# Causal attention stage with scores computed in both orientations and row maxima carried as contraction rows

### What does this kernel compute?

```python
def _L0_attn_a_ref(x, ln_gamma, ln_beta, Wq, bq, Wk, bk, Wv, bv, Wo, bo):
    xn = (x - mu) * jax.lax.rsqrt(var + LN_EPS) * ln_gamma + ln_beta
    q, k, v = heads(xn @ Wq + bq), heads(xn @ Wk + bk), heads(xn @ Wv + bv)
    q, k = apply_rope(q), apply_rope(k)
    scores = jnp.einsum('bhid,bhjd->bhij', q, k) / jnp.sqrt(jnp.float32(D_HEAD))
    scores = scores * mask + (1.0 - mask) * -1000000000.0      # mask: lower triangle
    probs = jax.nn.softmax(scores, axis=-1)
    out = jnp.einsum('bhij,bhjd->bhid', probs, v)
    ...
    return x + out @ Wo + bo

x = x + attn_a(layernorm(x)); x = x + ffn(layernorm(x))
x = x + attn_b(layernorm(x)); x = x + ffn(layernorm(x))
```

### What does the change do?

Attention a gets a function of its own, `causal_attention`, which works in groups of four heads, four groups a sequence, 16 slots a group. For a group it makes the scores once with queries on the partitions; the mask of the diagonal block is added by a second matmul (identity times a triangle of large negative numbers) into the same PSUM region, and VectorE only takes row maxima out of PSUM. GpSimd splits the maxima of the group into three bfloat16 parts, TensorE turns them into rows, ScalarE copies them negated, and four DMAs write them as rows 96 to 98 beneath the query stack, whose partners in the key stack are ones. Then the scores are made again with keys on the partitions and 99 contraction rows, so that they come out with the maximum already subtracted; ScalarE takes the exponential out of PSUM, and GpSimd zeroes what lies beyond the diagonal. The probabilities of all queries of a key tile weigh the values in one matmul a head. The stacks are loaded a group at a time, the cosine product moves from GpSimd to VectorE, and all four projections of the first sequence come before its scores.

```diff
-SLOTS = len(Q_PARTS)
-KROWS = SLOTS * DH
-LOADS = 16 * 2 * SLOTS
+STACKED = len(Q_PARTS)
+KROWS = STACKED * DH
...
+TILE_SLOTS = 16
+SLOTS = TILE_SLOTS * (H // G)
+FIRST_PASS = (tuple((3, (j,)) for j in range(G)) + tuple((2, (j,)) for j in range(G))
+              + ((1, (0, 1)), (1, (2, 3)), (0, (0, 1)), (0, (2, 3))))
+SECOND_PASS = FIRST_PASS[0:10] + ((0, (0, 1, 2, 3)),)
+FIRST_AT = (0, 1, 3, 4, 6, 7, 8, 10, 11, 12, 14, 15)
+SECOND_AT = (0, 1, 3, 4, 6, 7, 8, 10, 11, 12, 14)
+FIRST_RING, SECOND_RING = 3, 2
+NF, NS = len(FIRST_PASS), len(SECOND_PASS)
+TOP_AT = 18
+TOP_TURN_AT = 20
+TOP_STORE_AT = 22
+SECOND_LAG = 26
+MASK_AT = (33, 38, 41, 43)
+WEIGH_AT = (35, 40, 43, 45)
+O_COPY_AT, O_TURN_AT, UNIT_AT = 46, 47, 48
+STATS_AT, APPLY_AT, SCALE_AT = (5, 11), (10, 16), (9, 15)
+USES = (("z", 0, 21), ("z", 1, 24), ("item", 0, 27), ("item", 1, 33), ("heads", 0, 37), ("heads", 1, 40),
+        ("out", 0, 43), ("out", 1, 46), ("item", 2, 49), ("item", 3, 55), ("v", 0, 59), ("v", 1, 62))
+USE_AT = {(kind, n): s for kind, n, s in USES}
...
+LOAD_AT = (48, 60, 74, 90)
...
+TOP_ROWS = KROWS + NPART
...
+        q_stack = [sb(f"q_stack{g}", [TOP_ROWS, G, L], BF16) for g in range(NG)]
+        k_stack = [sb(f"k_stack{g}", [TOP_ROWS, G, L], BF16) for g in range(NG)]
...
+        first_ps = [ps(f"first_ps{i}", [P, L]) for i in range(FIRST_RING)]
+        second_ps = [ps(f"second_ps{i}", [P, L]) for i in range(SECOND_RING)]
+        o_ps = ps("o_ps", [P, L])
+        misc, turn_ps = ps("misc", [P, L]), ps("turn_ps", [P, L])
...
+            def load_group(p, g):
+                t, h = g // 2, g % 2 * G
+                since(sp, rescored, at(p, NG * NS, (g + 1) * NS - NG * NS))
+                sp.sem_inc(dma_gate, 1)
+                for i in range(2):
+                    sp.wait_ge(parts_saved[i], at(p, 32, 16 * t + 16))
+                    sp.sem_inc(dma_gate, 1)
+                for i, (stack, order) in enumerate(((q_stack[g], Q_PARTS), (k_stack[g], K_PARTS))):
+                    for slot, part in enumerate(order):
+                        sp.dma_start(stack[DH * slot:DH * (slot + 1), :, :],
+                                     scratch[2 * t + i][part].rearrange("(h d) n -> d h n", d=DH)[:, h:h + G, :])\
+                            .then_inc(stack_loaded[g], 16)
+            def store_top(b, g):
+                sp.wait_ge(top_copied, at(b, NG, g + 1))
+                sp.sem_inc(dma_gate, 1)
+                for j in range(G):
+                    sp.dma_start(q_stack[g % NG][KROWS:TOP_ROWS, j, :], top_rows[NPART * j:NPART * (j + 1), :])\
+                        .then_inc(top_stored, 16)
...
+            def split_top(b, g):
+                now = top[:, g % 2, :, :]
+                pool.wait_ge(maxed, at(b, NG * NF, (g + 1) * NF))
+                since(pool, top_turned, at(b, NG, g))
+                pool.sem_inc(pool_gate, 1)
+                pool.tensor_copy(top_parts[:, :, :, 0], now).then_inc(top_step, 1)
+                pool.wait_ge(top_step, at(b, 3 * NG, 3 * g + 1))
+                pool.tensor_tensor(top_rest[:, :, :], now, top_parts[:, :, :, 0], ALU.subtract).then_inc(top_step, 1)
+                pool.wait_ge(top_step, at(b, 3 * NG, 3 * g + 2))
+                pool.sem_inc(pool_gate, 1)
+                pool.tensor_copy(top_parts[:, :, :, 1], top_rest[:, :, :]).then_inc(top_step, 1)
+                pool.wait_ge(top_step, at(b, 3 * NG, 3 * g + 3))
+                pool.tensor_tensor(top_parts[:, :, :, 2], top_rest[:, :, :], top_parts[:, :, :, 1], ALU.subtract)\
+                    .then_inc(top_split, 1)
+            def mask(b, g, k):
+                last = max(i for i, (c, _) in enumerate(SECOND_PASS) if c == NT - 1 - k)
+                pool.wait_ge(exps_done, at(b, NG * NS, g * NS + last + 1))
+                pool.sem_inc(pool_gate, 1)
+                pool.affine_select(out=probs[k][:, :, 0:P], in_=probs[k][:, :, 0:P], compare_op=ALU.is_ge, fill=0.0,
+                                   base=0, pattern=[[0, G], [1, P]], channel_multiplier=-1).then_inc(masked, 1)
...
+            def rope_cosine(p, i):
+                kind, t = items[i]
+                dve.wait_ge(item_biased, at(p, NI, i + 1))
+                since(dve, qk_ready, at(p, NI, i))
+                dve.scalar_tensor_tensor(out=rope_c[:, :], in0=misc[:, :], scalar=vec["b" + kind][:, t:t + 1],
+                                         in1=cos[:, :], op0=ALU.add, op1=ALU.mult).then_inc(cos_done, 1)
...
+            def row_max(b, g, i):
+                n = g * NF + i
+                c, heads = FIRST_PASS[i]
+                keys = (c + 1) * P
+                if i == 0:
+                    since(dve, top_split, at(b, NG, g - 1))
+                dve.wait_ge(scored, at(b, NG * NF, n + 1))
+                dve.tensor_reduce(out=top[:, g % 2, c, heads[0]:heads[-1] + 1],
+                                  in_=first_ps[n % FIRST_RING][:, 0:len(heads) * keys]
+                                  .rearrange("p (j k) -> p j k", k=keys), op=ALU.max, axis=AX.X).then_inc(maxed, 1)
...
+                dve.memset(k_stack[g][KROWS:TOP_ROWS, :, :], 1.0).then_inc(stacks_set, 1)
...
+            def copy_top(b, g):
+                act.wait_ge(top_turned, at(b, NG, g + 1))
+                since(act, top_stored, at(b, 16 * H, 16 * G * g))
+                act.activation(top_rows[:, :], turn_ps[0:G * NPART, :], ACT.Copy, scale=-1.0).then_inc(top_copied, 1)
+            def exps(b, g, i):
+                n = g * NS + i
+                c, heads = SECOND_PASS[i]
+                k, queries = NT - 1 - c, (c + 1) * P
+                if i == 0 or SECOND_PASS[i - 1][0] != c:
+                    since(act, pv_done, at(b, NG * NT, NT * (g - 1) + k + 1))
+                act.wait_ge(rescored, at(b, NG * NS, n + 1))
+                act.activation(probs[k][:, heads[0]:heads[-1] + 1, :],
+                               second_ps[n % SECOND_RING][:, 0:len(heads) * queries]
+                               .rearrange("p (j q) -> p j q", q=queries), ACT.Exp, scale=SCALE).then_inc(exps_done, 1)
+            def copy_o(b, g):
+                since(act, o_turned, at(b, NG, g))
+                act.wait_ge(pv_done, at(b, NG * NT, NT * (g + 1)))
+                act.activation(o_sb[:, :], o_ps[:, :], ACT.Copy).then_inc(o_copied, 1)
...
+            def score(b, g, i):
+                n = g * NF + i
+                c, heads = FIRST_PASS[i]
+                keys, out = (c + 1) * P, first_ps[n % FIRST_RING]
+                if i == 0:
+                    pe.wait_ge(stack_loaded[g], at(b, GROUP_LOADS, GROUP_LOADS))
+                since(pe, maxed, at(b, NG * NF, n - FIRST_RING + 1))
+                for e, j in enumerate(heads):
+                    pe.matmul(out[:, e * keys:(e + 1) * keys], q_stack[g][0:KROWS, j, c * P:(c + 1) * P],
+                              k_stack[g][0:KROWS, j, 0:keys], start=True, stop=False)
+                    ins = pe.matmul(out[:, (e + 1) * keys - P:(e + 1) * keys], ident_bf[:, :], later_bf[:, :],
+                                    start=False, stop=True)
+                ins.then_inc(scored, 1)
+            def turn_top(b, g):
+                since(pe, unit_done, at(b, NG, g - 2 + 1))
+                if isinstance(b, int) and b == 0 and g == 1:
+                    pe.wait_ge(top_copied, 1)
+                pe.wait_ge(top_split, at(b, NG, g + 1))
+                for t in range(NT):
+                    ins = pe.matmul(turn_ps[0:G * NPART, t * P:(t + 1) * P],
+                                    top_parts[:, t, :, :].rearrange("p j a -> p (j a)"), ident_bf[:, :],
+                                    start=True, stop=True)
+                ins.then_inc(top_turned, 1)
+            def score_again(b, g, i):
+                n = g * NS + i
+                c, heads = SECOND_PASS[i]
+                k, queries = NT - 1 - c, (c + 1) * P
+                if i == 0:
+                    pe.wait_ge(top_stored, at(b, 16 * H, 16 * G * (g + 1)))
+                since(pe, exps_done, at(b, NG * NS, n - SECOND_RING + 1))
+                for e, j in enumerate(heads):
+                    ins = pe.matmul(second_ps[n % SECOND_RING][:, e * queries:(e + 1) * queries],
+                                    k_stack[g % NG][:, j, k * P:(k + 1) * P], q_stack[g % NG][:, j, k * P:L],
+                                    start=True, stop=True)
+                ins.then_inc(rescored, 1)
+            def weigh(b, g, k):
+                if k == 0:
+                    since(pe, o_copied, at(b, NG, g))
+                    pe.wait_ge(placed, at(b, NG, g + 1))
+                pe.wait_ge(masked, at(b, NG * NT, NT * g + k + 1))
+                for j in range(G):
+                    ins = pe.matmul(o_ps[VW * j:VW * (j + 1), k * P:L], values[:, k, g % NG * G + j, :],
+                                    probs[k][:, j, :], start=(k == 0), stop=(k == NT - 1), tile_position=(0, VW * j))
+                ins.then_inc(pv_done, 1)
+            def turn_o(b, g, more):
```

(43 more changed lines are left out.)

500 lines of the change are left out of this document (added).

### What did one profiled run look like?

One profiled execution on the slowest core, in us unless ns is written; L12 is line 12 of the kernel. 1 busy time (PEld: TensorE's weight loads), 2 busy tenths in 40 slices (PEclk: granted clock), 3 DMA queues, 4 the chain that ended last, 5 costly groups with the idle time before them and its releaser, 6 DMA issues. The chain is left out here.

```text
span 4223.8 us, 98618 instructions
## 1 busy us (share of the span) xinstructions
PE 3696.7 (88%) x29218; PEld 2455.8 (58%) x29218; DVE 3511.9 (83%) x9546; ACT 2112.2 (50%) x4487; POOL 1236.1 (29%) x1017
## 2 busy tenths in 40 slices
PE   4888888888887888888599999999999997888888
PEld 2555555555554666666366666666666664666666
DVE  7888888888886998998488788888878886999997
ACT  3556656665663222222366666666666663222222
POOL 3333333333331444444211111111111111444443
PEclk8999999999998999999799999999999998999999
DMA  3453353353450111111533332333333220111111
GB/s 96 82 105 81 78 104 78 80 105 75 81 104 21 37 37 37 37 37 37 143 65 70 73 68 57 62 57 68 73 70 66 57 56 22 38 37 37 37 37 35
DMA packets 268210, 268.62 MB, mean 64 GB/s; under 512 B 23760, under 2 KB 257104, under 8 KB 267856
## 3 DMA queue, kind: packets, MB, share of 16 engines
q1 hardware_dynamic: 257616, 247.62, 27.7%
q10 hardware_dynamic: 10240, 16.79, 1.6%
HBM read 163.65 MB, written 83.89 MB: 59 GB/s over the span
## 5 line engine op out<-in xcount | busy, mean ns | idle before, releaser
L597 DVE CUSTOM_DVE_ANT_0 b_biased<-b_s_ps,b_table 128x512 f32<-128x512 f32 x1024 | 692.1, 684 | 195.7 <-PE b_s_ps L851 185.4
L745 ACT ACTIVATE b_probs<-b_t_ps 128x512 f32<-128x512 f32 x1024 | 610.4, 596 | 426.0 <-PE b_t_ps L861 426.0
L861 PE MATMUL b_t_ps<-b_flip,b_shifted 128*128 128x128 f32 x4096 | 634.9, 278 | 0.7 <-DVE b_shifted L608 0.4
L861 PEld LDWEIGHTS b_t_ps<-b_flip,b_shifted 128*128 128x128 f32 x4096 | 527.0, 144 | 117.8 <-DVE b_shifted L608 13.9
L597 DVE CUSTOM_DVE_ANT_0 a_biased<-a_s_ps,a_table 128x128 f32<-128x128 f32 (+3 forms) x1024 | 487.3, 485 | 106.7 <-PE a_s_ps L851 46.5
L745 ACT ACTIVATE a_probs<-a_t_ps 128x128 f32<-128x128 f32 (+3 forms) x1024 | 441.7, 436 | 259.0 <-PE a_t_ps L861 237.9
L861 PE MATMUL a_t_ps<-ident,a_shifted 128*128 128x128 f32 x2560 | 470.9, 283 | 101.1 <-DVE a_shifted L608 95.5
L851 PE MATMUL b_s_ps<-b_k_stack,b_q_stack 96*128 96x512 bf16 x1024 | 404.2, 396 | 76.8 <-issue 52.2
L608 DVE TENSOR_SCALAR b_shifted<-b_biased,b_top 128x512 f32<-128x512 f32 x768 | 429.1, 559 | 3.0 <-PE b_t_ps L861 3.0
L861 PEld LDWEIGHTS a_t_ps<-ident,a_shifted 128*128 128x128 f32 x2560 | 297.4, 142 | 224.1 <-DVE a_shifted L608 121.1
L1349 PE MATMUL f_down<-wd_t,f_h_t 128*128 128x256 f32 x1536 | 421.6, 433 | 5.0 <-DVE f_x_out L1224 3.4
(11 more groups left out here) (161 smaller groups left out, 6222.6 us busy)
## 6 DMA issues: line engine op xcount, KB each, us to landing
qk_parts<-a_parts SPq DMA_DIRECT2D x64, 384.0 KB, 2.7
a_q_stack<-qk_parts SPq DMA_DIRECT2D x192, 128.0 KB, 4.6
a_k_stack<-qk_parts SPq DMA_DIRECT2D x192, 128.0 KB, 4.4
qk_parts<-b_parts SPq DMA_DIRECT2D x64, 384.0 KB, 2.5
b_q_stack<-qk_parts SPq DMA_DIRECT2D x192, 128.0 KB, 4.3
b_k_stack<-qk_parts SPq DMA_DIRECT2D x192, 128.0 KB, 4.6
a_swapped<-a_plain ACTq DMA_DIRECT2D x128, 128.0 KB, 2.1
a_x_in<-in_x SPq DMA_DIRECT2D x16, 512.0 KB, 5.1
```

The costliest lines, as they stand in the source:

```text
L597: dve.tensor_tensor_reduce(out=biased[:, n % RING, 0:keys], in0=s_ps[n % RING][:, 0:keys], in1=table[:, 0 if rotary else head, first:first ...
L745: act.activation(probs[:, u % 2, m % G, 0:keys // P, :], t_ps[m % 2][:, 0:keys].rearrange("p (k q) -> p k q", q=P), ACT.Exp, scale=-1.0 if ...
L861: ins = pe.transpose(t_ps[m % 2][:, k * P:(k + 1) * P], shifted[:, m % RING, k * P:(k + 1) * P], (ident if rotary else flip)[:, :])
```

### How fast was the old version?

| what | before |
| --- | --- |
| median of 3 runs | 4226.36 us |
| profiled execution: its span | 4223.8 us |
| PE busy (share of the span) | 3696.7 us (88%) |
| PEld (weight loads) | 2455.8 us (58%) |
| DVE | 3511.9 us (83%) |
| ACT | 2112.2 us (50%) |
| POOL | 1236.1 us (29%) |
| first and last transpose of attention a begin at | 62.5 and 1310.8 us |
| HBM traffic | 163.65 MB read, 83.89 MB written |

### Faster or slower?

Run time went down by 2.8%.

The changed kernel takes 4110.34 us, the median of 4 runs (4098.39 to 4123.11), against 4224.66 us before on the same chip: 0.9724 of it, 95% interval 0.9701 to 0.9747, that is 114 us less. The profiled execution has a span of 4102.9 us, before 4223.8.

The account below looks back on a forecast made before the run. TensorE and VectorE both bound attention a before, and TensorE would stay the limit after. 184 us less over 16 sequences, some 15 us given back at start and drain, the rest unchanged: about 4055 us, range 3940 to 4150.

Parts of the forecast that it names:

- The step that failed: Attention a: TensorE goes from 67.7 to 57 us a sequence and stays the limit, VectorE at some 43 us.
- 29.4 us of transposes: TensorE in attention a: the transposes for the shift go, 470.9 / 16 = 29.4 us a sequence by the records.
- 19 us of second scores and masks: TensorE in attention a: work added a sequence, 12 us for the repeated scores and about 7 for mask matmuls.
- an idle share: TensorE in attention a: about 12% idle as before, with some waits in a group's chain, makes 57 us about 65.
- The 25.2 us taken off VectorE: VectorE in attention a: the shift that subtracts the maximum goes, 402.8 / 16 = 25.2 us a sequence.
- The 12 us for second scores and 7 for masks: TensorE a sequence: second scores at most 19.6 us, say 12 as records overlap; 64 mask matmuls of 128 columns about 7.
- the wide weighing: TensorE in attention a: weighing the values in wide matmuls saves a little; no size given.
- a gain of 184 us: Attention a: 16 sequences, each 11.5 us shorter, from 76.5 to about 65 us, make 184 us less.
- the 76.5: Attention a before the change: time between outputs of sequences, (1324.5 - 176.8) / 15 = 76.5 us.
- Start and drain: Ends of attention a: a start holding four items, not two, and a drain of 50 slots for 26 give back some 15 us.
- The slow case: TensorE sits out each group's maxima chain, 6 us for 64 groups: 384 us added, about 4440 us; slower had chance 0.07.

### Why was the prediction right in direction and too large?

**The main cause is the time taken off VectorE.** The change took the pass that subtracts the maximum (the shift) off VectorE, whose load a sequence fell from 66.6 us (384.9 of 450 us, at 77.9 us a sequence) to 42.5 (283.3 of 450, at 67.5). Without this relief the gain is gone: with VectorE time put back into the changed kernel (28.2 us a sequence on values that nothing reads, where the shift took 25.2) it took 4226.81 us, and before the change it took 4227.6 on that chip. The 3.0 us a sequence by which it exceeds the shift are 48 us in all; if each of them costs no more than its own length, at least 68 of the 116 us lost again come from VectorE time that the shift had taken before. The granted clock fell with it, from 0.97 to 0.90; what share that has, no run tells.

The relief alone is not all of it. With the shift left out of the kernel before (ScalarE's part of it too), and none of the new order put in, one execution took 4164.65 us against 4224.76: 60 of the 114 us. In the scoring a sequence took 77.9 us before, 73.8 with the relief alone, 75.5 with all of the change but the relief, and 67.5 with both. Each part by itself brings 4.1 and 2.4 us; both at once bring 10.4.

**The step that failed: that TensorE, at 57 us a sequence, stays the limit.** The prediction took 29.4 us of transposes off TensorE, put 19 us of second scores and masks on, and read the pace from what remained plus an idle share. By the records the load came out as it said, 58.1 us, and the fall of the records, 10.8 us from 68.9, is about that of the pace, 10.4. But this load does not set the pace of the changed kernel. With VectorE time put back the same matmuls ran at 75.5 us a sequence; with the 64 mask matmuls left out TensorE's records fell to 55.5 us, and a sequence took 67.35 us and not 67.53. For the kernel before the evidence is weaker. With 96 of 160 transposes left out the time rose by 65 us in one execution, at a lower granted clock, and TensorE waited 61.5 us of 500 for the shift where it had waited 41.7; but at that clock TensorE's records fell only to 67.1 us, so the run hardly lightened TensorE at all. So it is the run with the time put back that shows that TensorE's lighter work does not bring the gain without the relief of VectorE. That it has no share in the gain is not shown.

The busy shares misled here. TensorE looked as busy as VectorE, 88% against 86% of a steady window, but its records overlap far more: a mask matmul with a record of 0.22 us delayed the next one by 0.06, a transpose with 0.27 by 0.11, while on VectorE an instruction with a record of 0.41 us delayed the next one by 0.33. And TensorE's largest wait was for VectorE's shift.

**Luck in the sum.** That the time still fell inside the range is partly luck. The 25.2 us taken off VectorE stood in the working but had no price in the sum. The 12 us for second scores and 7 for masks were estimates that no row gave: by the records of the changed kernel they are 16.5 and 13.3 us a sequence, and by the distance between starts the masks are 3.8. That the total of the records still came near 57 is due to savings that the sum did not count, such as the wide weighing, 3.9 us by its records.

**Part of the shift was waiting too.** The added subtraction over 128x384 takes 0.41 us undisturbed, but 0.59 on average and up to 2.47 us. The timelines of the run with the time put back show why. On VectorE (start, duration):

```profile
522.64 0.41 DVE L1404 TENSOR_REDUCE a_top<-a_first_ps 128x2 f32<-128x256 f32 x1
522.97 2.47 DVE L1408 TENSOR_SCALAR a_extra<-a_cos,a_v_bq 128x384 f32<-128x384 f32 x1
```

And on GpSimd in the same run:

```profile
522.88 2.35 POOL L1270 TENSOR_TENSOR a_x_res<-a_res_next,a_bo_row 128x1024 f32<-128x1024 f32 x1 [1.11 <-DVE a_x_out L1430]
```

The long subtraction begins while a GpSimd addition runs and ends 0.2 us after it; three others close by, of 1.10, 0.85 and 1.48 us, also ended 0.2 us after the GpSimd instruction within which they began. The shift in the kernel before shows the same pattern: over 128x256 it averaged 0.83 us in 500 us of the scoring, more than the 0.63 over 128x512, and the undisturbed ones over 128x256 took 0.34. The row maxima read PSUM and keep to 0.68 us at 512 columns. The Trainium skill says in SBUF — State Buffer, section SBUF: two separate sides, that some VectorE operations share a pair of ports with GpSimd, and that whichever starts first holds it for its whole instruction; the timeline agrees.

**Terms that were off in size.** The prediction gave the scoring a gain of 184 us, from 76.5 us a sequence to 65. It was 165.5 us, from 77.9 to 67.5; the 76.5 was too low because it averaged over outputs that include the shorter last sequence, whose output came 50 us after the one before it. Start and drain were put at 15 us together and cost 40. The start lost 22.7 us: all four projections, their rotations and the values now come before the first score, between the steps that quantise the feed-forward weights on VectorE, whose last one ended at 72.5 us and not at 55.9. The drain lost 17.3 us. Leaving out TensorE's wait for the stored maxima gave 6.2 of them back; that the rest is the longer chain of the last group is argued, not shown. So 18.5 us less in the scoring and 25 more at the ends make most of the 55 us between 4055 and 4110.

**The slow case.** The prediction gave it a small chance that TensorE would sit out 6 us for each group's maxima, from their split to their store; that did not come: it waited 23 us in 500 for them, 0.8 us a group, and leaving the wait out brought 20 us, 12.8 of them within attention a.

**What the old order could not use.** Without the shift the kernel before gained 60 us, not 114, though VectorE was as free as after the change. TensorE then waited for normalisations, 16 a sequence, which share one PSUM bank with the projections; with 96 of 160 transposes left out too, that was 81 us of 500, and taking one cause of it away (the wait for the swapped pairs) brought 41 us more, to 4105.65 us, about the time of the changed kernel. The changed kernel normalises four times a sequence and in another bank, which it shares only with the turned maxima, and its waits for VectorE at `misc` are 1.8 us of 500. So it is shown that the relief is needed and that the old hand-offs kept a part of it back, 2.7 us a sequence for the swapped pairs; that the new hand-offs make up all of the difference, with no share for TensorE's lighter work, is not shown.

**What stays open:** what sets the 67.5 us now. Half the maxima, no mask matmuls, and no wait for the maxima each gave 0.2 to 0.4 us a sequence. Without the mask matmuls, and without the wait for the maxima, the time freed went into other waits. With half the maxima TensorE still waited for them nearly as long, 29.0 us of 500 and not 32.9, though VectorE's work had fallen from 283 to 221 us of 450.

### What carries over to other kernels?

Where two engines are both busy for nearly 90% of a stage, look at which one waits for the other: here TensorE's largest wait was for VectorE's shift, and TensorE's records overlap far more than VectorE's. To learn which relief carries a gain, put the same time back, or leave it out, on one engine alone; here that showed that the gain hangs on VectorE, where the sum over records had named TensorE. Do it for both engines: the run for TensorE is missing here. Count start and drain of a deeper pipeline as terms of their own, by what must come before the first and after the last piece of work.

### What did the runs show of the hardware?

TensorE's clock fell when work was taken from it: with one transpose a step and not one to four the granted clock in the scoring went from 0.97 to 0.86, 1.2 GHz for part of the time in place of 2.4, and the kernel became slower, 4289.97 us in one execution against 4224.76. Two neighbouring windows of 10 us of that run (length, PE with its matmuls, PEld, DVE, ACT, POOL, clock, DMA share, GB/s):

```profile
600.00:610.00 10.00, 9.16 (x87) 4.58 (x87) 8.52 (x35) 6.06 (x17) 1.27 (x1) 1.00 0.07 27
610.00:620.00 10.00, 7.72 (x41) 3.10 (x41) 7.40 (x25) 4.92 (x11) 2.62 (x3) 0.66 0.00 0
```

The clock was full where TensorE ran 87 matmuls and 0.66 where it ran 41; which of the two came first these rows do not say. The Trainium skill says in TensorE: Matmul & The Clock Gate, section Part 1: The HAM clock gate, that the clock is throttled by default and that activity releases it; the two rows agree as far as they go. TensorE's busy time over a long stretch does not tell the clock here: it was busy 370 of 450 us in this run, at 0.86, and 371 of 450 in the changed kernel without its mask matmuls, at 0.96.

An fp32 subtraction over 128x384 from SBUF to SBUF on VectorE took 0.41 us, or up to 2.47 us when it began during a GpSimd instruction, as shown above; nothing in its own row but the spread of 399 to 2471 ns gives that away.
